# Group averages of the normalization statistics on VectorE's shuffles instead of TensorE products

**Profiler page.** The page is one execution under the profiler, slowest core; times in us unless marked ns, Lnnn a source line. Parts: engine busy times, 40 slices in busy tenths (PEclk is TensorE's granted clock), DMA queues, the critical chain, the costliest instruction groups (busy, mean ns, idle before and its releaser), DMA issues.

```text
span 1905.0 us, 25568 instructions
## 1 busy us (share of the span) xinstructions
PE 1841.6 (97%) x9759; PEld 956.1 (50%) x9759; DVE 1791.7 (94%) x1993; ACT 1393.9 (73%) x1689; POOL 123.0 (6%) x242
## 2 busy tenths in 40 slices
PE   1879999999999999999999999999999999999999
PEld 0435455555555555555555555555555555555554
DVE  8999999999999999999999999999999999999982
ACT  6877777777778777777777778777777777775542
POOL 1000000000000000000000000000000000000000
PEclk9989999999999999999999999999999999999999
DMA  8656566565666656566566665656666665654421
GB/s 274 188 153 201 173 189 189 169 190 182 189 175 185 190 172 190 183 189 187 172 189 176 190 180 181 190 175 190 179 188 184 180 189 169 189 170 123 130 77 78
DMA packets 162346, 336.46 MB, mean 177 GB/s; under 512 B 75760, under 2 KB 133360, under 8 KB 162224
## 3 DMA queue, kind: packets, MB, share of 16 engines
q1 hardware_dynamic: 130032, 129.75, 29.5%
q0 software_dynamic: 32192, 205.08, 29.2%
HBM read 206.31 MB, written 102.76 MB: 162 GB/s over the span
## 4 chain that ended last, share of the span: by engine, by line
PE 94%; DVE 2%; ACT 1%; issue 1%; DMA 1%; SPq 0%; POOL 0%; DVEq 0%; ACTq 0%; POOLq 0%
PE banks L931 91%; PE banks L988 2%; DMA xs<-x 1%; DMA xb<-x 0%; ACT junk L445 0%; SPq L278 0%; DVE x L682 0%; DVE v L705 0%; ACT xb L382 0%; ACT x L390 0%; DVE v L707 0%; DVE v L706 0%; PE banks L917 0%; DVE tmp L649 0%; DVE tmp L650 0%
## 5 line engine op out<-in xcount | busy, mean ns | idle before, releaser
L931 PE MATMUL banks<-x,w_hi 128*128 128x444 f16 (+3 forms) x4032 | 833.6, 352 | 0.0
L931 PE MATMUL banks<-v,w_sum 128*128 128x444 f16 (+1 forms) x2688 | 584.4, 354 | 14.3 <-issue 10.4
L931 PEld LDWEIGHTS banks<-x,w_hi 128*128 128x128 f16 x4032 | 395.1, 98 | 367.2 <-issue 1.8
L445 ACT ACTIVATE junk<-xs,shift 128x1792 f16<-128x1792 f32 x216 | 384.2, 1779 | 42.1 <-DVE shift L567 41.0
L931 PEld LDWEIGHTS banks<-v,w_sum 128*128 128x128 f16 x2688 | 263.5, 99 | 257.1 <-issue 13.5
L419 ACT ACTIVATE xs<-banks,w_pow 128x448 f32<-128x448 f32 x224 | 139.9, 625 | 268.5 <-PE banks L988 268.4
L931 PE MATMUL banks<-v,w_lo 128*128 128x444 f16 (+1 forms) x1344 | 328.0, 353 | 2.6 <-ACT m L407 2.6
L931 PE MATMUL banks<-v,w_hi 128*128 128x444 f16 (+1 forms) x1344 | 328.0, 353 | 0.0
L682 DVE SCALAR_TENSOR_TENSOR x<-z,params,x 128x1792 f16<-128x1792 f32 x112 | 233.1, 2081 | 18.6 <-ACT x L390 18.4
L676 DVE SCALAR_TENSOR_TENSOR z<-xs,params,mask_c 128x1792 f32<-128x1792 f32 x112 | 232.7, 2078 | 0.1
L399 ACT ACTIVATE m<-banks 128x448 f16<-128x448 f32 x224 | 121.6, 543 | 147.7 <-PE banks L931 147.7
(11 more groups left out here) (92 smaller groups left out, 1235.2 us busy)
## 6 DMA issues: line engine op xcount, KB each, us to landing
xs<-x POOLq DMA_DIRECT2D x112, 896.0 KB, 4.9
xb<-x SPq DMA_DIRECT2D x444, 224.0 KB, 4.2
out<-xs POOLq DMA_DIRECT2D x111, 896.0 KB, 3.8
mask_c<-mask_b SPq DMA_DIRECT2D x448, 56.0 KB, 2.1
xs<-x SPq DMA_DIRECT2D x4, 224.0 KB, 7.2
v<-weight SPq DMA_DIRECT2D x1, 576.0 KB, 3.8
out<-xs POOLq DMA_DIRECT2D x1, 448.0 KB, 2.8
out<-xs SPq DMA_DIRECT2D x1, 448.0 KB, 2.5
```

Of the source, the lines that this page charges most:

```text
L445: nc.scalar.activation(junk[:, :], xs[:, p, pix(k)], ACT.Square if square else ACT.Identity, bias=shift[:, 0:1], scale=1.0, accum_out=sums ...
L931: return nc.tensor.matmul(dst[:, :, u:v], w, src[:, :, u + dx:v + dx], start=start, stop=stop, skip_group_check=True)
```

**Starting point.**

| what | value |
|---|---|
| time, median of 3 runs (lowest to highest) | 1907.56 us (1906.35 to 1908.48) |
| profiled execution, its own time | 1906.79 us |
| span in the profile | 1905.0 us |
| TensorE matmuls, busy | 1841.6 us (97%) |
| VectorE busy | 1791.7 us (94%), 1993 instructions |
| ScalarE busy | 1393.9 us (73%) |
| GpSimd busy | 123.0 us (6%) |
| DMA | 336.46 MB, mean 177 GB/s |

**Computes.**

```python
def _gn(v, G=32, eps=1e-5):
    g = v.reshape(B_, G, C_ // G, H_, W_)
    m = jnp.mean(g, axis=(2, 3, 4), keepdims=True)
    s = jnp.var(g, axis=(2, 3, 4), keepdims=True)
    return ((g - m) / jnp.sqrt(s + eps)).reshape(v.shape)
...
xs = sparsify_input(x)       # keeps 2 of each 4 channels, by magnitude
ws = sparsify_weight(weight)
out = jax.lax.conv_general_dilated(xs, ws, (1, 1), ((1, 1), (1, 1)), ...) + bias
...
x = x + conv(_gn(x), weight, bias)
```

**Patch.** The group averages are made on VectorE. `stream_shuffle` hands each partition the value of the partition whose number differs in bit 0, then in bit 1; after two additions each partition holds the sum of its group of four. To let the same sums serve the block layout, that layout puts the quarter `q` of group `g` on partition `4 g + q`, where it was `32 q + g`; so the block loads and the mask moves go to and from every fourth partition. The two averaging matrices and their loads, the three f32 products and their semaphore waits on TensorE are gone.

```diff
-                    sp.dma_start(dst[GROUPS * q:GROUPS * (q + 1), :, :], x_block[b, :, :, px]).then_inc(done, 16)
+                    sp.dma_start(dst[q:P:QUARTERS, :, :], x_block[b, :, :, px]).then_inc(done, 16)
...
-                                 mask_b[GROUPS * q:GROUPS * (q + 1), :, :]).then_inc(mask_moved, 16)
+                                 mask_b[q:P:QUARTERS, :, :]).then_inc(mask_moved, 16)
...
-            sp.dma_start(avg_c[:, :], avg_chan).then_inc(consts_in, 16)
-            sp.dma_start(avg_b[:, :], avg_block).then_inc(consts_in, 16)
...
-            def keep_means(n, p, b_set):
-
-                dve.wait_ge(group_mean, n + 1)
-                V.tensor_copy(params[:, p, 0:1], stat_cell(b_set, 0)).then_inc(mean_kept, 1)
-                V.tensor_scalar(params[:, p, 1:2], stat_cell(b_set, 1), -1.0, None, ALU.mult).then_inc(negmean_kept, 1)
+            def group_step_done(ins):
+                steps_made[0] += 1
+                ins.then_inc(group_step, 1)
+                dve.wait_ge(group_step, steps_made[0])
+
+            def group_sum(col):
+
+                for n, turned_by in enumerate((1, 2)):
+                    src = col if n == 0 else turn[:, 1:2]
+                    group_step_done(V.stream_shuffle(turn[:, 0:1], src, [lane ^ turned_by for lane in range(32)]))
+                    group_step_done(V.tensor_tensor(turn[:, n + 1:n + 2], src, turn[:, 0:1], ALU.add))
+
+            def keep_means(n, p):
+
+                dve.wait_ge(chan_stats, n + 1)
+                group_sum(cstat[:, 0:1])
+                V.tensor_scalar(params[:, p, 0:1], turn[:, 2:3], 1.0 / BLOCK, None, ALU.mult).then_inc(mean_kept, 1)
+                V.tensor_scalar(params[:, p, 1:2], turn[:, 2:3], -1.0 / BLOCK, None, ALU.mult).then_inc(negmean_kept, 1)
...
-            def keep_var(n, b_set):
-                dve.wait_ge(group_var, n + 1)
-                V.tensor_scalar(small[:, 2:3], stat_cell(b_set, 2), EPS, None, ALU.add).then_inc(var_eps, 1)
+            def keep_var(n):
+                dve.wait_ge(chan_var, n + 1)
+                group_sum(small[:, 1:2])
+                V.tensor_scalar(small[:, 2:3], turn[:, 2:3], 1.0 / BLOCK, EPS, ALU.mult, ALU.add).then_inc(var_eps, 1)
...
-            def mean_products(n, b_set):
-                pe.wait_ge(chan_stats, n + 1)
-                nc.tensor.matmul(stat_cell(b_set, 0), avg_c[:, :], cstat[:, 0:1], start=True, stop=True)
-                nc.tensor.matmul(stat_cell(b_set, 1), avg_b[:, :], cstat[:, 0:1], start=True,
-                                 stop=True).then_inc(group_mean, 1)
-
-            def var_product(n, b_set):
-                pe.wait_ge(chan_var, n + 1)
-                nc.tensor.matmul(stat_cell(b_set, 2), avg_c[:, :], small[:, 1:2], start=True,
-                                 stop=True).then_inc(group_var, 1)
...
-                if s == means_at(b) and more:
-
-                    pe.wait_ge(even_done, t + 2)
-                    mean_products(b + 1, bank_set(p, s, -1))
...
-                if s == means_at(b) and more:
-
-                    var_product(b + 1, bank_set(p, s, -1))
```

More of the change, by code:

```diff
@@ L47, with conv_kernel @@
 MSCALE = 2.0 ** -13
-def conv_kernel(nc, x, weight, bias, ident, inject, avg_chan, avg_block, out):
+def conv_kernel(nc, x, weight, bias, ident, inject, out):
     x_chan = x.rearrange("b c h w -> b c (h w)")
@@ L95, in conv_kernel @@
         inject_s = sb("inject_s", [P, P], F16)
-        avg_c = sb("avg_c", [P, P], F32)
-        avg_b = sb("avg_b", [P, P], F32)
+        turn = sb("turn", [P, 4], F32)
         bias_s = sb("bias_s", [P, 1], F32)
@@ L117, in conv_kernel @@
         w_trans = banks[:, :, :, :].rearrange("p a b n -> p (a b) n").bitcast(F16)
-        def stat_cell(b_set, n):
-            return banks[:, b_set, 0, TPIX + n:TPIX + n + 1]
         weight_space = v16[:, :, :, :, :, :].rearrange("p r v n h w -> p (r v n h w)").bitcast(F32)
@@ L186, in conv_kernel @@
         chan_stats = sem("chan_stats")
-        group_mean = sem("group_mean")
         mean_kept = sem("mean_kept")
@@ L191, in conv_kernel @@
         chan_var = sem("chan_var")
-        group_var = sem("group_var")
+        group_step = sem("group_step")
         var_eps = sem("var_eps")
@@ L608, in channel_stats @@
                 V.bn_aggr(out=cstat[:, :], in_=tuples[:, :, :].rearrange("p a b -> p (a b)")).then_inc(chan_stats, 1)
-            def keep_means(n, p, b_set):
-                dve.wait_ge(group_mean, n + 1)
-                V.tensor_copy(params[:, p, 0:1], stat_cell(b_set, 0)).then_inc(mean_kept, 1)
-                V.tensor_scalar(params[:, p, 1:2], stat_cell(b_set, 1), -1.0, None, ALU.mult).then_inc(negmean_kept, 1)
+            steps_made = [0]
+            def group_step_done(ins):
[12 more added lines that the diff above has]
+                V.tensor_scalar(params[:, p, 1:2], turn[:, 2:3], -1.0 / BLOCK, None, ALU.mult).then_inc(negmean_kept, 1)
                 dve.wait_ge(mean_kept, n + 1)
@@ L804, in _ @@
             V.tensor_tensor(wlo32, wsp, whr, ALU.subtract).then_inc(w_rest, 1)
-            keep_means(0, 0, SETS - 1)
+            keep_means(0, 0)
             dve.wait_ge(w_rest, 1)
@@ L808, in _ @@
             dve.sem_inc(w_ready, 1)
-            keep_var(0, SETS - 1)
+            keep_var(0)
             compare(0, 0, 0, 0)
@@ L860, in late_slot @@
                 sparse(t + 3, *ahead(i, p, s, 3))
-                keep_means(b + 1, 1 - p, bank_set(p, s, -1))
+                keep_means(b + 1, 1 - p)
                 low(t + 3, *ahead(i, p, s, 3))
@@ L865, in late_slot @@
                 threshold(t + 4, *ahead(i, p, s, 4))
-                keep_var(b + 1, bank_set(p, s, -1))
+                keep_var(b + 1)
                 dve.wait_ge(quad_done, QUADS * (t + 1))
@@ L989, in last_step @@
                                  skip_group_check=True).then_inc(quad_done, 1)
-            pe.wait_ge(consts_in, 64)
-            mean_products(0, SETS - 1)
-            var_product(0, SETS - 1)
+            pe.wait_ge(consts_in, 32)
             pe.wait_ge(w_ready, 1)
@@ L1005, in _ @@
             ins.then_inc(bits_set, 1)
-            pe.wait_ge(var_eps, 1)
             first_step(0, 0, 0, 0)
@@ L1012, in slot @@
                 second_step(t, p, s, 0)
-                if s == use_at(b) and more:
-                    pe.wait_ge(negmean_kept, b + 2)
-                    pe.wait_ge(var_eps, b + 2)
                 first_step(t, p, s, 1)
                 last_step(t, p, s, 0)
-                if s == means_at(b) and more:
-                    pe.wait_ge(even_done, t + 2)
-                    mean_products(b + 1, bank_set(p, s, -1))
                 second_step(t, p, s, 1)
@@ L1042 @@
     nc = bacc.Bacc("TRN2", target_bir_lowering=False, num_devices=1, dynamic_dma_scratch_size=1024)
-    chan, spot = np.arange(P), np.arange(P)
     eye = np.eye(P, dtype=np.float16)
@@ L1051 @@
         "inject": inject,
-        "avg_chan": ((chan[:, None] // BLOCK == spot[None, :] // BLOCK) / BLOCK).astype(np.float32),
-        "avg_block": ((chan[:, None] // BLOCK == spot[None, :] % GROUPS) / BLOCK).astype(np.float32),
     }
```

**Outcome.** Change in run time: +0.97%.

| | before | after |
|---|---|---|
| time, median of 5 runs (lowest to highest) | 1907.82 us (1906.35 to 1908.48) | 1926.31 us (1925.76 to 1926.48) |
| ratio, 95% interval | | 1.0097 (1.0086 to 1.0109) |
| profiled execution: own time, span | 1906.79 us, 1905.0 us | 1925.76 us, 1924.0 us |
| matmuls / VectorE busy | 1841.6 / 1791.7 us | 1838.7 / 1810.7 us |

The change makes the kernel 18.5 us slower.

The account below looks back on a forecast made before the run. TensorE was taken to bound the kernel (busy 239.93 of 240 us), VectorE close behind. About 20 us over 15 images, less 2 for the last, plus about 1 at the start: 1907.6 + 19 = 1926 us, range 1911 to 1937.

Parts of the forecast that it names:

- The saving on TensorE: Six matrix passes per image removed from TensorE: about 0.5 us per image, 7.5 us over the 15 images in the loop.
- The cost on VectorE: Eight dependent one-column instructions per image at 0.2 us each: 0.8 us in `keep_means`, 0.8 in `keep_var`, 1.6 us per image.
- The slack at the crossing that the prediction named: Slot after the means, second crossing: subtraction ends at 939.83, product starts at 940.10, so 0.27 us of slack.
- the wait was expected at one place: At the second crossing after the means TensorE waits about 1.8 us; net +1.3 us per image, about 20 us over 15.
- The start: Where VectorE prepares the first image: about 1 us more, less what two constant loads gave back.
- more slack at the last images: The last images have more slack, which takes 2 us off the roughly 20 us over 15 images.
- The transfers: Strided partitions of the block and mask transfers keep their sizes; nothing was put on them.
- The strongest counter-case: VectorE catches up in idle time before the crossing, TensorE keeps its 7.5 us: near 1901 us; chance of faster 0.09.

**Why the prediction was right.**

The main cause of the slowdown: eight small instructions that depend on one another stand in VectorE's program order ahead of two subtractions (the crossings), whose results TensorE's last product of a half needs with almost no slack. Per image VectorE reaches the later crossing 1.46 us later, 0.22 us of that is slack, and 1.24 us is added to the 114.46 us that an image took. With these eight instructions taken out of the changed kernel (and nothing in their stead) it took 1904.34 us, where with them it took 1926.31 us. Added to a kernel that still makes its averages on TensorE, they brought it from 1906.95 to 1926.86 us.

Point by point:

- The saving on TensorE was put at 0.5 us per image, and not expected to come out. In the trace the products had stretched two distances by 0.36 and 0.13 us, so the size holds. With the products and the eight steps both in the kernel it took 1926.86 us, as late as without the products: nothing of the saving came out. Its full amount, 7.3 us over 15 images, was out of reach even without the new work: with no averaging on either engine the kernel took 1904.34 us, 3.2 us below the 1907.54 us of the kernel before beside it, as VectorE's second crossing in the slot of the means had just 0.04 us of slack.
- The cost on VectorE was put at 0.2 us a step and 1.6 us per image. The steps follow each other at 0.19 us; the delay at the crossings is 0.79 and 1.46 us. It falls short of 1.6 us by the smaller step, and because what stood there before was slower: the read of the variance ran 0.19 us ahead of the next instruction, its replacement 0.08 us.
- The slack at the crossing that the prediction named, the second in the slot after the means, was read as 0.27 us, from the end of the subtraction. A waiting product starts 0.44 us after the start of the subtraction, so it was 0.22 us. Both sizes were a little too large and cancel in part: 1.3 us per image forecast, 1.24 measured.
- One step missed: the wait was expected at one place, that crossing, and the prediction overlooked that a crossing one slot earlier had only 0.04 us. TensorE loses 0.75 us there and the rest later. The sum per image is not changed by it, as the later crossing sets the total. But it matters for a repair: moving the variance part and the scale behind the later crossing brought the kernel to 1918.52 us and no further, for the most part because the earlier wait stayed (0.95 us of idle time at 701.33 us).
- The start was put at 1 us; the first product that needs a crossing came 1.47 us later (64.49 and 65.96 us). This is one trace each: with the variance part moved later, in a program that is the same up to there, it came at 66.91 us. At the first averaging inside the loop, where the order of work is another, TensorE lost 0.8 us more than before (its distances grew from 0.24 + 0.16 to 0.68 + 0.53 us over 8.15), and at the last one 0.68 us instead of 1.24, since VectorE there has no later image's shift to measure (two instructions, 0.68 us from 912.97 to 913.65 us in the kernel before). The prediction took off 2 us for more slack at the last images; the first and the last averaging together took off 1.0. The spans differ by 19.0 us, and the parts add up to 1.5 + 0.8 + 13 x 1.24 + 0.7 = 19.1. That the forecast met the time to 0.3 us is in part luck: 20 - 2 + 1 was forecast, and 18.6 - 1.0 + 1.5 came.
- The transfers got nothing in the sum, and the new placement of the block layout alone took 1906.95 us, ratio 0.9997 (0.9988 to 1.0007) to the kernel before.
- The strongest counter-case, that VectorE catches up in its idle time, fails on place: VectorE's idle time (8 us in 240) lies elsewhere, and from the channel statistics to the later crossing (912.81 to 939.44 us in the kernel before) its timeline shows none. With the variance part and the scale moved behind that crossing, 7.8 us came back at equal work (VectorE busy 1810.6 and 1810.7 us).

**What to carry to other kernels.**

An engine that is busy nearly all the time (here 239.93 of 240 us) is the bottleneck of the average, but a place in its program can still hang on another engine. Before work is moved to an engine with 3% idle, look for that engine's next deadline: the slack there decides what a tenth of a microsecond costs, and work taken off the busy engine ahead of a tight wait only lengthens the wait. If small dependent work has to go on such an engine, put it behind the deadline, where there is slack.

**What was not expected of the hardware.**

**The new placement lets the transfers finish sooner.** The table of transfers of the kernel before, and then of the kernel before with the new placement alone (size, median us from issue to landing):

```profile
xb<-x SPq DMA_DIRECT2D x444, 224.0 KB, 4.2
...
mask_c<-mask_b SPq DMA_DIRECT2D x448, 56.0 KB, 2.1
```

```profile
xb<-x SPq DMA_DIRECT2D x444, 224.0 KB, 3.4
...
mask_c<-mask_b SPq DMA_DIRECT2D x448, 56.0 KB, 1.9
```

The same 130032 packets of their queue took 22.8% of the 16 engines' span instead of 29.5%. The time did not move: from us 70 to 1880 the waits of all engines list these transfers once, 0.7 us on ScalarE before and 0.2 us with the new placement. The Trainium skill, SBUF — State Buffer, section on the DMA port swizzle (Door 1), says that DMA bandwidth depends on how many of 16 ports the partitions reach, and by its mapping 32 neighbouring partitions reach 8 of them and every fourth partition all 16. The trace agrees in direction; that the ports are the cause was not tested.

**A wait can be missing from the idle time.** The kernel before already had one wait per image that its waits don't list. The first crossing in the slot of the means (VectorE's subtraction at 914.72 us) is followed by its product at 915.16, after 0.44 us, and the distance from the product of the half before is 8.34 us, 0.19 us longer than an undisturbed 8.15. In the kernel with no averaging on either engine the product after the next crossing came 8.48 us after the one before it, 0.33 us longer than 8.15, and the profile showed 0.16 us of idle time: about 0.17 us hides behind the modelled ends of the matmuls. Where nothing is waited for, the modelled ends overlap the next start by as much. In the kernel before, TensorE's row ahead of the product at 940.10 us is

```profile
938.40 1.87 PE L931 MATMUL banks<-x,w_hi 128*128 128x448 f16 x9
```

and by it these nine products end at 940.27, 0.17 us after the next has started. The Trainium skill, Perfetto Trace Analysis, section Identifying the Most-Contended Engine, says that the busy share of matmuls is not a good measure of how close one is to the roofline, because pipelined instructions look smaller in the trace. The trace agrees that the busy time misleads, but here it errs the other way and hides a wait. Starts compared from one repetition to the next show such waits.

**For one-column instructions the wait for the one before is most of the price.** The two scalings that both read the finished sum start 0.07 us apart, the dependent steps, each behind a semaphore wait for the one before, 0.19 us. Three rows of VectorE at the start of the kernel after (the first two wait for the same sum, the second for nothing more, the third for the first):

```profile
27.97 0.15 DVE L619 TENSOR_SCALAR params<-turn 128x1 f32<-128x1 f32 x1
28.04 0.14 DVE L620 TENSOR_SCALAR params<-turn 128x1 f32<-128x1 f32 x1
28.16 0.16 DVE L622 TENSOR_TENSOR small<-cstat,params 128x1 f32<-128x1 f32 x1
```

The Trainium skill, VectorE: DVE Perf Modes, section The DRAIN you can't avoid, says for a chain of copies that a semaphore after each costs nothing extra. For these tiny instructions the trace differs: a step that waits for the one before starts 0.12 us later than one that doesn't. How much of this is the semaphore and how much the dependence was not separated.
